# The stores of an intermediate image, issued from ScalarE's queue in place of SyncE's

**Profiler page.** The page is one execution under the profiler, slowest core; times in us unless marked ns, Lnnn a source line. Parts: engine busy times, 40 slices in busy tenths (PEclk is TensorE's granted clock), DMA queues, the critical chain, the costliest instruction groups (busy, mean ns, idle before and its releaser), DMA issues. The chain is left out here.

```text
span 2990.0 us, 63991 instructions
## 1 busy us (share of the span) xinstructions
PE 2711.2 (91%) x24146; PEld 2464.9 (82%) x24146; DVE 1696.3 (57%) x4911; ACT 655.4 (22%) x1461; POOL 314.1 (11%) x217
## 2 busy tenths in 40 slices
PE   4699855649999999999999996999999999999995
PEld 1372222229999999999999996999999999999995
DVE  8636778864444444566666664444444466666665
ACT  2431154544002555200000004100455500000000
POOL 0000077830000000000002220000000000002220
PEclk9799987769999999999999998999999999999998
DMA  8300079989500000000004989920000000000997
GB/s 352 131 4 1 9 204 263 269 250 194 48 0 0 0 0 0 0 0 0 0 0 58 125 98 237 133 23 0 0 0 0 0 0 0 0 0 0 106 126 105
DMA packets 898708, 204.44 MB, mean 68 GB/s; under 512 B 793568, under 2 KB 892000, under 8 KB 892384
## 3 DMA queue, kind: packets, MB, share of 16 engines
q1 hardware_dynamic: 898656, 203.73, 34.8%
HBM read 136.60 MB, written 67.11 MB: 68 GB/s over the span
## 5 line engine op out<-in xcount | busy, mean ns | idle before, releaser
L1059 PE MATMUL bank<-line,taps 128*128 128x128 f32 x20320 | 2274.1, 274 | 38.1 <-DVE line L1094 36.4
L1059 PEld LDWEIGHTS bank<-line,taps 128*128 128x128 f32 x20320 | 2273.3, 191 | 38.7 <-DVE line L1094 36.6
L1082 DVE SCALAR_TENSOR_TENSOR line<-bank,y 128x128 f32<-128x128 f32 x2032 | 675.4, 332 | 1061.0 <-PE bank L1059 1055.2
L1084 DVE SCALAR_TENSOR_TENSOR y<-bank,y 128x128 f32 (+1 forms) x1520 | 565.7, 372 | 0.0
L1039 ACT ACTIVATE y<-fresh 64x128 f32 (+1 forms) x1024 | 325.1, 317 | 710.1 <-DVE fresh L1084 704.1
L933 POOL TENSOR_TENSOR y<-y,res 128x1024 f32<-128x1024 f32 x48 | 113.7, 2410 | 2156.7 <-DVE y L1084 2051.6
L735 PE MATMUL bank<-z,c 128*128 128x512 f32 x256 | 147.2, 729 | 99.6 <-DVE x L861 96.8
L1028 ACT ACTIVATE y<-y,gn_bias,gn_scale x128 | 93.7, 802 | 615.7 <-DMA y<-x_rows 613.6
L735 PEld LDWEIGHTS bank<-z,c 128*128 128x128 f32 x256 | 57.4, 236 | 188.7 <-DVE x L861 121.7
L1084 DVE SCALAR_TENSOR_TENSOR fresh<-bank,y 128x128 f32<-128x128 f32 x512 | 143.4, 280 | 0.0
L798 POOL TENSOR_TENSOR x<-x,half 128x512 f32<-128x512 f32 x96 | 119.4, 1271 | 18.5 <-DVE x L856 18.4
(11 more groups left out here) (121 smaller groups left out, 555.1 us busy)
## 6 DMA issues: line engine op xcount, KB each, us to landing
xb<-in_x SPq DMA_DIRECT2D x16, 2048.0 KB, 17.5
xc<-in_x SPq DMA_DIRECT2D x32, 1024.0 KB, 9.8
x_rows<-x SPq DMA_DIRECT2D x64, 512.0 KB, 7.9
y<-x_rows SPq DMA_DIRECT2D x32, 1024.0 KB, 11.6
res<-x_rows SPq DMA_DIRECT2D x128, 256.0 KB, 6.4
out<-y SPq DMA_DIRECT2D x48, 512.0 KB, 10.9
out<-y SPq DMA_DIRECT2D x32, 160.0 KB, 3.9
out<-y SPq DMA_DIRECT2D x16, 128.0 KB, 2.7
```

What stands on the lines that cost most here:

```text
L1059: last = nc.tensor.matmul(sums(c, sweep, parity), taps[:, sweep * SHIFTS + d, :], line[:, c, :, d:d + W2], start=(d == 0), stop=(d == SHIF ...
L1082: nc.vector.scalar_tensor_tensor(out=inner(line, c), in0=sums(c, sweep, parity), scalar=0.0, in1=src, op0=ALU.max, op1=ALU.add).then_inc(l ...
L1084: nc.vector.scalar_tensor_tensor(out=dst, in0=sums(c, sweep, parity), scalar=0.0, in1=src, op0=ALU.max, op1=ALU.add).then_inc(y_ready[c], 1)
```

**Old kernel.**

| what | value |
|---|---|
| time of the profiled execution | 2991.79 us |
| its span in the profile | 2990.0 us |
| first and last matmul of the bands in `head` (L735) | 377.9 and 621.3 us |
| first and last start of the 64 stores (L714) | 400.5 and 640.4 us |
| 380 to 640 us: busy VectorE, GpSimd, ScalarE, TensorE | 212.02, 198.52, 129.32, 145.14 us |
| 380 to 640 us: share of time that the DMA engines are busy, and rate | 0.86, 244 GB/s |

**Computes.**

```python
x = x + haar_block(gn(x))     # Haar bands, 1x1 conv, norm, GELU, 3x3 depthwise, layer norm,
                              # two 1x1 convs, residual; then, in the part that is changed here:
#   b0..b3 = gelu(batchnorm(c2 @ h))          four bands of 64 channels
#   y = inverse_haar(b0, b1, b2, b3)          sums and differences of bands, times 0.5
#   x1 = x + y
x = x1 + four_sweeps(gn(x1))  # line by line recurrences, down, up, right, left
```

**Change tried.** The four stores of a pair of pieces move from SyncE's program to ScalarE's. SyncE keeps only the loads of `x` and the waits at the end. ScalarE issues the stores of pieces `u - 2` and `u - 1` after `half` of the even piece `u`, behind the same two waits, and those of the last two pieces after the loop. The number, shape and destination of the stores stay.

```diff
@@ @block.sync
                 if u + 2 < PIECES:
                     load(u + 2, u % 2)
-                if u % SRUN == SRUN - 1:
-                    sp.wait_ge(own_ready, u + 1)
-                    sp.wait_ge(pool_ready, u + 1)
-                    m = u // SRUN
-                    for bh in range(2):
-                        for dx in range(2):
-                            sp.dma_start(x1s[dx, :, k * XLINES:(k + 1) * XLINES, bh, p - SRUN + 1:p + 1, :],
-                                         x1[bh * C:(bh + 1) * C, m % 2, :, dx, :, :]).then_inc(x1_out[m % 2], 16)
@@ @block.scalar
+            def store(u):
+                k, p, m = u // PAIRS, u % PAIRS, u // SRUN
+                act.wait_ge(own_ready, u + 1)
+                act.wait_ge(pool_ready, u + 1)
+                for bh in range(2):
+                    for dx in range(2):
+                        act.dma_start(x1s[dx, :, k * XLINES:(k + 1) * XLINES, bh, p - SRUN + 1:p + 1, :],
+                                      x1[bh * C:(bh + 1) * C, m % 2, :, dx, :, :]).then_inc(x1_out[m % 2], 16)
@@ in the loop over pieces
                 act.wait_ge(lower_ready, u + 1)
                 nc.scalar.activation(half[:, q, :, :], half[:, q, :, :], ACT.Copy, scale=0.5).then_inc(half_ready, 1)
+                if u >= 2 and u % SRUN == 0:
+                    store(u - 1)
+            store(PIECES - 1)
             act.wait_ge(gn_sel, 1)
```

**Forecast.** The prediction took GpSimd's work, ScalarE's issues and GELUs in series to bound the head: 12.5, 1.4, about 0.4 and 6.2 give 20.5 us per cycle against 15.8; 15 x 4.7 = 70 us slower, so 3062 us, range 3015 to 3088.

**Outcome.** Slower: a run takes 3.1% more time than it did.

The kernel with the change takes 3085.74 us (median; 3082.99 to 3086.91), beside 2992.27 us for the kernel before (median of four): ratio 1.0309, 95% interval 1.0292 to 1.0327. It is 93 us slower; the profiled execution has a span of 3081.2 us. The loss lies in `head`: the first load of `sweeps` leaves at 742.81 us, where it left at 650.71.

What follows compares the result with a forecast made beforehand.

Steps and rivals of the forecast that it cites:

- Loads leave on time, and VectorE's wait for x goes: Head's second pass: loads no longer wait behind SyncE's four store issues, removing most of VectorE's 42.3 us wait for x.
- ScalarE must wait for GpSimd's additions first: ScalarE after half: it waits for GpSimd's additions, ending at 528.24 us where half ended at 525.64, before issuing stores.
- The chain: Head's two-piece cycle: GpSimd's work 12.5 us, two GELUs 1.4, handoffs about 0.4, issues 6.2, together 20.5 us.
- GpSimd stands still through the issues and two GELUs, and the cycle is the sum: Head's loop: GpSimd idles through four issues and two GELUs, so a cycle takes 20.5 us instead of about 15.8.
- The issues take 6.2 us: ScalarE's four store issues, on a queue without loads: estimated 6.2 us, somewhat under SyncE's 7.0 to 7.6.
- Fifteen longer cycles, and the last group leaves as before: Store groups in head: fifteen inside the loop cost 4.7 us more each, 70 us slower; the last group is unchanged.
- VectorE and the transfers stay behind the chain: Head's loop: VectorE, with 13 us of work per cycle, and transfers, with more time for the same bytes, do not limit.
- The other side, about 2970 us if ScalarE were hardly held up: Rival in head: GpSimd stays ahead, wait for x shrinks by about half, near 2970 us; faster by over 0.2%: chance 0.09.

**Why the direction and the mechanism came out as predicted, and the size fell short.**

**The main cause.** The change makes ScalarE stand for 8.0 us per pair of pieces while it issues four stores, ahead of GELUs that GpSimd needs at once. GpSimd stands with it, and the time from one group of stores to the next grows from 15.9 to 22.2 us. The 14 intervals between the 15 groups in the loop make 88.5 us of the loss (310.6 us in place of 222.1), the last interval, up to the final group, 3.6 us (17.9 in place of 14.3). With the same four stores, still issued by ScalarE, moved behind those GELUs, the kernel takes 3004.49 us instead of 3085.74; split into two and two, it takes 2998.98. (The 95% ranges of these two overlap, so neither is shown to be the faster.)

- **Loads leave on time, and VectorE's wait for x goes.** Right: a load's issue fell to 0.33 us (median 1.96 us before, 440 to 600 us), its landing from 9.8 to 4.9 us after issue, and the wait of 42.3 us is gone.
- **ScalarE must wait for GpSimd's additions first.** It does, 2.7 us each time. That alone costs nothing: with the wait put into ScalarE and the stores left on SyncE the time is 2995.02 us, ratio 1.0002 (0.9993 to 1.0012). The chain needs the issuing.
- **GpSimd stands still through the issues and two GELUs, and the cycle is the sum.** Right as a mechanism: in one cycle it idles 9.69 us, behind 7.97 us of issuing and 1.45 of GELUs, which with 12.5 us of its own work makes the 22.2 us.
- **The issues take 6.2 us.** This is the step that failed in size: they take 8.0 (7.8 to 8.3 in 14 of the 15 groups). The estimate took away the loads on the same queue, but the loads on the other queue still slow the issuing. With the loads left out a group takes 6.2 us, a cycle 20.5, and the kernel is 71.5 us slower, where the prediction had 6.2, 20.5 and 70. So the loads account for 22.0 us, most of the 24 us between the 3062 us forecast and the 3085.74 measured, which is only 2 us inside the range of 3015 to 3088. Loads do not always add 1.8 us to a group: with the stores behind the GELUs and every load made, a group takes 6.9 us on the mean. In the kernel with the change a load leaves just ahead of the stores (510.76 and 511.02 us); that this timing makes the difference was not tried.
- **Fifteen longer cycles, and the last group leaves as before.** Nearly: 14 intervals grow by 6.3 us each, and the last by 3.6.
- **VectorE and the transfers stay behind the chain.** Right: VectorE waits 128.2 us for ScalarE, and the DMA engines are busy 0.67 of the time instead of 0.93.
- **The other side, about 2970 us if ScalarE were hardly held up.** This was too hopeful. In the two kernels whose issues from ScalarE are least in GpSimd's way (behind the GELUs, and two and two), the wait for x is gone as well, but VectorE waits 45.5 and 42.2 us for stores to land, and they end at 3004.49 and 2998.98 us. With two and two the DMA engines are at 0.92 again. So the wait that the loads leave behind comes back as a wait for stores. That the shared transfers are what is left there fits these numbers; so does the later issue of the stores, and the two were not separated. A kernel that holds up no computing engine at all was not run.

The Trainium skill, in "DMA: Bandwidth & Descriptors", section "Issuing engines are not separate DMA queues", says that transfers started by ScalarE and SyncE run on the same 16 DMA engines and interleave. The traces fit that: a group of stores on one queue takes 6.2 us without and 8.0 us with loads on the other. The same section calls the issuing engine's time usually small beside the transfer; here it is not: a store's issue takes 2.0 us on the mean of a group and 5.0 us for the third, beside 7.9 us from issue to landing.

**What to carry to other kernels.**

Price a transfer's issue on the engine that issues it, from its duration in the issuing engine's timeline, and count it as work of that engine at that place in its program; busy time leaves it out. Before moving issues to a compute engine, ask who needs its next result: behind that result, or in pairs set apart, the same stores cost 12 and 7 us here instead of 93. Freeing SyncE's queue gave nothing back in these runs, with the DMA engines 0.87 to 0.92 busy: a wait for loads turned into a wait for stores.

The Trainium skill, in "Perfetto Trace Analysis", section "DMA Optimizations", suggests one engine for inputs and another for outputs; here that sped up the loads (4.9 us in place of 9.8) and still cost 3.1%, as the engine for the outputs had work that others waited for.

**What the runs showed of the hardware.**

Four stores of 512 KB in a row are not four equal issues: 0.60, 0.70, 5.01 and 1.58 us on ScalarE in a group ahead of the GELUs, 0.60, 0.73, 3.11 and 2.14 us in one behind them. Of 29 pairs set apart 18 take 1.3 to 1.6 us and 11 take 1.8 to 3.0. A load of 1 MB on a queue that holds no stores takes 0.33 us to issue. By the program a load moves 8 KB runs and a store 512-byte runs; whether the number of runs, the bytes or something else decides when the third store is held was not tried. Issuing time also depends on the transfers of another queue: 6.2 us per group without loads and 8.0 us with them, where the stores stand ahead of the GELUs.
